# Four reductions in place of a minimum, a cast and a subtraction for the softmax shift rows

## The chip, the cores and the metric

The kernel runs on all 8 cores of one Trainium2 chip. The cores don't talk to each other: each computes 128 of the 1024 rows of the output, and each computes the keys and values of all 1024 rows for itself. The metric is the device time of the slowest core in microseconds. The kernel before takes 101.06 us, the median of 3 runs that lie between 100.65 and 101.24 us.

## What is computed

The reference is one transformer layer with adaptive normalisation, on x of shape 1 x 1024 x 256, in float32:

```
mod = silu(c) @ wmod, split into sa, ca, ga, sb, cb, gb
h = layernorm(x) * (1 + ca) + sa
q, k, v = split(h @ Wqkv + bqkv)          # 16 heads of 16, keys and values in 4 groups
scores = einsum(q, k) / 16
prob = softmax(scores)                    # over all 1024 keys
x = x + ga * ((prob @ v) @ Wout + bout)
h = layernorm(x) * (1 + cb) + sb
x = x + gb * moe(h)                       # 8 experts, 2 of them weighted per row
```

The softmax is where the change lies. The exponential needs the maximum of every row of scores subtracted first. The scores are large here, so this is needed for the result.

## The kernel before

The work is written by hand for each engine, in program order, with semaphores between engines. An engine runs its own list from top to bottom and waits where its list says so.

Each core has 128 queries, 16 heads in 4 groups u = 0 to 3 of 4 heads. The attention runs in two passes over the scores.

- The pass for the maxima: for each head n and each half of the keys, TensorE multiplies the 128 queries of the head with 512 keys into one of three PSUM banks (`half_scores`, L925), and VectorE reduces the 512 columns to the negated maximum (`half_max`, L668), written to `neg_half`. There are 32 such pairs. The bank ring is three deep, so TensorE waits when it is three ahead (`max_done`).
- The shift rows: when both halves of the heads of a group are reduced, `split_shift` takes the smaller of the two negated maxima (L702, into `neg_max`), rounds it to the reduced-precision matmul type fp32r (L706, column `hi` of `qx`), and stores what the rounding lost (L708, column `lo` of `qx`). Group 0 is done in two parts of 2 heads, the other three groups in one of 4 heads, so `split_shift` runs five times. TensorE then transposes the rows of `qx` into PSUM (`shift_rows`, L943), and ScalarE copies them as the operand `q_exp` (`shifted_queries`, L466). The key operand has rows of ones at these two places, so that the matmul subtracts the maximum by itself.
- The pass for the exponentials: TensorE multiplies 128 keys with the shifted queries of the heads of a group (`unit_scores`, L956), ScalarE takes the exponential from PSUM (L475), and TensorE multiplies the probabilities with the values (`values`, L971).

The order on TensorE is a table, `BETWEEN`: behind each `unit_scores` it lists which maxima matmuls, shift transposes, value matmuls and other small steps come next. The list is fixed, so a step that must wait holds all that stands behind it. VectorE's list has the 32 `half_max` in order, with `split_shift` behind heads 1, 3, 7, 11 and 15, then a small step `scale_b` (L722) behind head 3, the normalisation of the first group's output (L677, L679, L681) behind head 13, and later the rounding of some expert weights to fp32r (`gu_high`, L692).

Beside this, ScalarE rounds the first expert weights to fp32r (L489), and GpSimd subtracts the rounded from the unrounded weights (L368, two tensors read from SBUF, 512 columns), and works out the gates of the residuals (L376 to L393). Behind the attention come the output projection, the second normalisation, the router and the 8 experts. There TensorE runs almost without a gap.

Of the kernel before, what the change touches and what calls it, by code (L numbers as in the profile page):

```python
# [8 lines left out]
F32 = mybir.dt.float32  # L9
F32R = mybir.dt.float32r  # L10
ALU = mybir.AluOpType
ACT = mybir.ActivationFunctionType
AXIS_X = mybir.AxisListType.X
# [3 lines left out]
P = 128  # L17
# [5 lines left out]
H, G, HD = 16, 4, 16  # L23
# [12 lines left out]
HALVES = KT // HALF  # L36
# [5 lines left out]
MAX_BANKS = 3  # L42
# [36 lines left out]
def adaln_block(nc, first, x, wmod_a, wmod_b, wqkv, rows, wout, rwt, bgu, bdown, wgu, wdown, out):  # L79

    with ExitStack() as ctx:
        def sb(name, shape, dt=F32):
            return ctx.enter_context(nc.sbuf_tensor(name, shape, dt))
# [36 lines left out]
        def w_down(e):  # L120
# [31 lines left out]
        q_max, q_exp = (queries[:, i * G * HPG * P:(i + 1) * G * HPG * P].rearrange("p (g i t) -> p g i t", g=G, t=P)  # L152
                        for i in range(2))
        v_op = sb("v_op", [P, KT, G, VW])
        neg_half = sb("neg_half", [P, HALVES, H])
        neg_max = sb("neg_max", [P, H])
        probs = sb("probs", [P, PROB_BUFS, 4, BLK])
        attn_raw = sb("attn_raw", [P, 2, BLK])
        summed = sb("summed", [P, HPG, HD + 1])
# [37 lines left out]
        ps = ctx.enter_context(nc.psum_tensor("ps", [P, 8, BLK], F32))  # L197
# [24 lines left out]
        max_full, max_done, max_joined, shift_hi, shift_lo, misc_full, misc_free, q_exp_ready = map(  # L222
            sem, ("max_full", "max_done", "max_joined", "shift_hi", "shift_lo", "misc_full", "misc_free", "q_exp_ready"))
# [21 lines left out]
        def heads_of(u, part):  # L245

            return slice(part * HPG // 2, HPG if part else HPG // 2) if u == 0 else slice(0, HPG)
# [5 lines left out]
        def max_step(n, half):  # L253

            return HALF_FIRST * half + n if n < HALF_FIRST else HALVES * n + half

        def rows_of(g):

            return (g % 2) * (P // 2)
# [301 lines left out]
        def _(dve):  # L561
# [89 lines left out]
            for g in range(G):  # L651
                at = rows_of(g)
# [12 lines left out]
            def half_max(n, half):  # L665
                at = max_step(n, half)
                dve.wait_ge(max_full, at + 1)
                nc.vector.tensor_reduce(neg_half[:, half, n:n + 1], ps[:, at % MAX_BANKS, :], AXIS_X,  # L668
                                        ALU.max, negate=True).then_inc(max_done, 1)

            def normalise_heads(u):
# [22 lines left out]
            def split_shift(step, u, part):  # L694

                heads = heads_of(u, part)
                at = rows_of(u) + 2 * HD
                hi, lo = qx[:, u, heads, at:at + 1], qx[:, u, heads, at + 1:at + 2]
                n = slice(HPG * u + heads.start, HPG * u + heads.stop)
                minus_max = neg_max[:, n].rearrange("p (h a) -> p h a", a=1)  # L700
                dve.wait_ge(max_done, max_step(n.stop - 1, 1) + 1)
                nc.vector.tensor_tensor(neg_max[:, n], neg_half[:, 0, n], neg_half[:, 1, n], ALU.min).then_inc(max_joined, 1)  # L702
                dve.wait_ge(max_joined, step)

                dve.wait_ge(qx_full, u + 1)
                nc.vector.tensor_copy(hi, minus_max).then_inc(shift_hi, 1)  # L706
                dve.wait_ge(shift_hi, step)
                nc.vector.tensor_tensor(lo, minus_max, hi.bitcast(F32), ALU.subtract).then_inc(shift_lo, 1)  # L708

            for n in range(HALF_FIRST):  # L710
                half_max(n, 0)
            for n in range(H):
                if n >= HALF_FIRST:
                    half_max(n, 0)
                half_max(n, 1)
                if n == HPG // 2 - 1:
                    split_shift(1, 0, 0)
                if n % HPG == HPG - 1:
                    split_shift(n // HPG + 2, n // HPG, 1)
                if n == HPG - 1:  # L720
                    dve.wait_ge(misc_full, misc_count(("scale",)))
                    nc.vector.tensor_scalar(scale_b[:, :], ps[:, 7, 0:C], 1.0, None, ALU.add).then_inc(misc_free, 1)  # L722
                if n == 3 * HPG + 1:
                    normalise_heads(0)
# [99 lines left out]
        def _(pe):  # L824
# [107 lines left out]
            def misc_free_before(what):  # L932
                n = MISC.index(what)
                if n:
                    pe.wait_ge(misc_free, n)

            def shift_rows(u, part):
                misc_free_before(("shift", u, part))
                if u == 0:
                    pe.wait_ge(q_ready, 1)  # L940
                pe.wait_ge(shift_lo, u + 1 + (part if u == 0 else 1))
                for i in range(HPG)[heads_of(u, part)]:
                    last = nc.tensor.transpose(ps[:, 7, i * P:(i + 1) * P], qx[:, u, i, :].bitcast(F32), ident)  # L943
                last.then_inc(misc_full, 1)
# [63 lines left out]
            def gate_chunk(b, c):  # L1008
# [21 lines left out]
            query_rows_for_max(3)  # L1030
            half_scores(2, 1)
            shift_rows(0, 0)
            head_scores(3)
            gate_chunk(0, 0)
            steps = {"head": head_scores, "values": values, "shift": shift_rows, "norm": head_rows, "attnT": attention_rows,
                     "gate": gate_chunk, "scale": mod_b_scales, "residual": residual}
            order = [(u, kt, part) for u, part in BETWEEN for kt in range(KT)]
# [156 lines left out]
```

## Time and profile before

| | before |
|---|---|
| median of 3 runs | 101.06 us |
| the profiled execution, its own time | 101.68 us |
| its span on the slowest core (core 1), first to last instruction | 99.9 us |
| spans of the 8 cores | 97.5 to 99.9 us |
| TensorE matmul busy | 83.8 us, 84% |
| VectorE busy | 65.6 us, 66% |
| ScalarE busy | 48.7 us, 49% |
| GpSimd busy | 42.7 us, 43% |

The profiled execution took 1.8 us more than its span; that is launch and end, which the trace doesn't show. Its time is 0.6 us above the median of the runs. In the chain of work that ended last TensorE has 63%, VectorE 16%, DMA 9% and ScalarE 6%. The shares of the whole span hide the stages: up to about 27 us the core waits for its inputs and builds the keys, from 27 to 57 us the maxima pass and the exponentials pass run together, up to 66.6 us the exponentials pass runs alone, and from 75.4 us the experts run. A row of the timeline reads: start and duration in us, engine, line, operation, output and inputs with their shapes, and, in brackets, how long the engine stood idle ahead of it and who ended that. Instructions of the same kind that follow each other are merged, with their count.

### The profile page before, as it was taken

Reading aid. Unit: us, or ns where it says so; the run is one execution under the profiler, and the core shown is the slowest. Engines: PE = TensorE matmul, PEld = TensorE weight load, DVE = VectorE, ACT = ScalarE, POOL = GpSimd, SP = SyncE. Lnnn points to the kernel's source line nnn. Section 1 sums busy time; section 2 is a strip of 40 time slices with the busy share of each in tenths; the row PEclk is TensorE's granted clock in tenths of the full one; section 3 lists DMA queues with packets and bytes.
Section 4 is the critical chain, followed back from the end, with each engine's and each line's share of the span. In section 5 each row is a group of like instructions: output and inputs, shape, how many; then the busy total and the mean of one; then the engine's idle time right before and its main releaser. Section 6 shows DMA issues by size and latency. Waiting matters only on the chain.

```text
span 99.9 us, 1615 instructions; the slowest of 8 cores (97.5 to 99.9 us)
## 1 busy us (share of the span) xinstructions
PE 83.8 (84%) x525; PEld 63.8 (64%) x525; DVE 65.6 (66%) x165; ACT 48.7 (49%) x108; POOL 42.7 (43%) x46
## 2 busy tenths in 40 slices
PE   0750499999996959999799999995899999999970
PEld 0740499897985948465554544544798878688850
DVE  0240755779989899979999729397448496445321
ACT  5000222535565958989467898930132562338210
POOL 7320320799000573999999587969020000000000
PEclk9999555589999999999999999999999999999998
DMA  2789989947688400399000000000000000000001
GB/s 59 103 78 286 362 157 301 394 184 249 210 358 253 203 0 0 85 374 381 10 0 0 0 7 0 0 3 0 0 0 7 0 0 0 0 0 3 0 0 53
DMA packets 2648, 10.28 MB, mean 103 GB/s; under 512 B 440, under 2 KB 704, under 8 KB 1744
## 3 DMA queue, kind: packets, MB, share of 16 engines
q1 hardware_dynamic: 2640, 10.18, 32.8%
q8 instruction: 4, 0.07, 0.3%
q14 instruction: 4, 0.03, 0.1%
HBM read 10.05 MB, written 0.13 MB: 102 GB/s over the span
## 4 chain that ended last, share of the span: by engine, by line
PE 63%; DVE 16%; DMA 9%; ACT 6%; issue 2%; SPq 1%; DVEq 0%
DMA w_mod_a<-in_wmod_a 9%; PE ps L971 8%; PE ps L956 7%; DVE neg_half L668 7%; PE ps L1119 7%; PE ps L868 5%; PE ps L828 4%; PE ps L1101 4%; PE ps L1097 4%; PE ps L1096 4%; PE ps L925 3%; PE ps L834 2%; PE ps L981 2%; PE ps L943 2%; DVE qx L706 2%
## 5 line engine op out<-in xcount | busy, mean ns | idle before, releaser
L668 DVE TENSOR_REDUCE neg_half<-ps 128x1 f32<-128x512 f32 x32 | 20.4, 683 | 1.5 <-PE ps L925 1.2
L475 ACT ACTIVATE probs<-ps 128x512 f32<-128x512 f32 (+1 forms) x40 | 19.2, 521 | 3.4 <-PE ps L956 3.0
L956 PE MATMUL ps<-queries,keys 128*128 128x512 f32 (+1 forms) x40 | 15.3, 417 | 0.2 <-ACT probs L475 0.2
L925 PE MATMUL ps<-keys,queries 128*128 128x512 f32 x32 | 11.7, 424 | 1.1 <-DVE neg_half L668 1.1
L368 POOL TENSOR_TENSOR queries<-early,gu_high 128x512 fp32r<-128x512 f32 x8 | 10.8, 1374 | 3.3 <-DVE gu_high L692 3.3
L956 PEld LDWEIGHTS ps<-queries,keys 128*128 128x128 f32 x40 | 7.3, 188 | 6.0 <-issue 2.5
L834 PE MATMUL ps<-first_sb 128*128 128x128 f32 x48 | 8.4, 333 | 3.0 <-DMA first_sb<-in_first 3.0
L325 POOL TENSOR_TENSOR rstd<-var_eps,minus_half 128x2 f32<-128x2 f32 (+1 forms) x5 | 3.7, 735 | 15.1 <-DVE var_eps L571 15.1
L834 PEld LDWEIGHTS ps<-first_sb 128*128 128x128 f32 x48 | 7.8, 244 | 3.1 <-DMA first_sb<-in_first 3.0
L368 POOL TENSOR_TENSOR gu_low_own<-gu_first,gu_high 128x512 fp32r<-128x512 f32 x4 | 5.1, 1279 | 10.8 <-ACT gu_high L489 10.8
L971 PE MATMUL ps<-probs,v_op 128*32 128x256 f32 x128 | 9.6, 389 | 0.0
L828 PE MATMUL ps<-silu_rep,w_mod_a 128*128 128x1 f32 x16 | 3.5, 352 | 4.9 <-DMA w_mod_a<-in_wmod_a 4.9
L411 ACT ACTIVATE early<-x_sb,minus_mean,rstd 128x256 f32<-128x256 f32 x4 | 2.4, 600 | 9.7 <-DVE minus_mean L588 9.7
L925 PEld LDWEIGHTS ps<-keys,queries 128*128 128x128 f32 x32 | 5.8, 188 | 2.1 <-issue 1.6
L794 DVE SCALAR_TENSOR_TENSOR probs<-probs,ps 128x256 f32<-128x256 f32 x8 | 3.3, 418 | 5.3 <-ACT probs L532 5.3
L828 PEld LDWEIGHTS ps<-silu_rep,w_mod_a 128*128 128x128 f32 x16 | 3.5, 330 | 5.2 <-issue 5.2
L539 ACT COPY probs<-ps 128x256 f32<-128x256 f32 x8 | 3.0, 373 | 7.8 <-PE ps L1110 7.6
L1096 PE MATMUL ps<-gu_high,keys 128*128 128x512 f32 x16 | 6.4, 397 | 0.0
L564 DVE BATCH_NORM_STATS2 stats<-x_sb 128x6 f32<-128x256 f32 x8 | 3.0, 416 | 4.9 <-DMA x_sb<-in_x 4.9
L868 PE MATMUL ps<-w_qkv,early 128*128 128x128 f32 x32 | 5.4, 338 | 0.4 <-DVE early L595 0.2
L868 PEld LDWEIGHTS ps<-w_qkv,early 128*128 128x128 f32 x32 | 5.0, 249 | 1.1 <-ACT early L418 0.6
L971 PEld LDWEIGHTS ps<-probs,v_op 128*32 128x32 f32 x128 | 2.8, 108 | 4.0 <-ACT probs L475 2.1
(140 smaller groups left out, 177.6 us busy)
## 6 DMA issues: line engine op xcount, KB each, us to landing
early<-in_wgu SPq DMA_DIRECT2D x3, 1024.0 KB, 5.6
x_sb<-in_x SPq DMA_DIRECT2D x4, 256.0 KB, 8.8
w_mod_b<-in_wmod_b SPq DMA_DIRECT2D x1, 1024.0 KB, 10.8
gu_first<-in_wgu SPq DMA_DIRECT2D x1, 1024.0 KB, 13.0
w_mod_b<-in_wdown SPq DMA_DIRECT2D x1, 1024.0 KB, 6.2
gu_first<-in_wdown SPq DMA_DIRECT2D x1, 1024.0 KB, 7.2
w_mod_a<-in_wmod_a SPq DMA_DIRECT2D x1, 512.0 KB, 9.1
w_qkv<-in_wqkv SPq DMA_DIRECT2D x1, 384.0 KB, 8.2
```

The source lines that it names most:

```text
L368: nc.gpsimd.tensor_tensor(gu_low[e][:, c, :], w_gu[e // 2][:, e % 2, c, :], gu_high[:, e, c, :].bitcast(F32), ALU.subtract).then_inc(gu_lo, 1)
L475: nc.scalar.activation(probs[:, quad % PROB_BUFS, kt % 4, cols], ps[:, MAX_BANKS + n % SCORE_BANKS, cols], ACT.Exp, scale=1.0 / HD).then_i ...
L668: nc.vector.tensor_reduce(neg_half[:, half, n:n + 1], ps[:, at % MAX_BANKS, :], AXIS_X, ALU.max, negate=True).then_inc(max_done, 1)
L828: last = nc.tensor.matmul(col, w[:, c, at:at + P], silu_rep[:, c, 0:1], start=(c == 0), stop=(c == C - 1))
L834: nc.tensor.matmul(ps[:, bank, 0:P], ident, ident, start=True, stop=True)
L868: last = nc.tensor.matmul(ps[:, 4 + half, at:at + 2 * KV], hT[:, c, t * P:(t + 1) * P], w_qkv[:, c, D:QKV], start=(c == 0), stop=(c == C - 1))
L925: nc.tensor.matmul(ps[:, at % MAX_BANKS, :], q_max[:, g, i, :], k_op[:, g // 2, half * BLK:(half + 1) * BLK], start=True, stop=True).then_ ...
L956: nc.tensor.matmul(ps[:, MAX_BANKS + n % SCORE_BANKS, cols], k_op[:, u // 2, kt * P:(kt + 1) * P], q_exp[:, u, heads, :].rearrange("p i t ...
L971: last = nc.tensor.matmul(ps[j * VW:(j + 1) * VW, 6, cols], v_op[:, 4 * part + j, u, :], probs[:, quad % PROB_BUFS, j, cols], start=(part ...
L1096: nc.tensor.matmul(ps[:, bank, :], h2_high[:, c, :], gu_high[:, e, c, :], start=False, stop=False)
L1097: nc.tensor.matmul(ps[:, bank, :], h2_high[:, c, :], gu_low[e][:, c, :], start=False, stop=False)
L1119: last = nc.tensor.matmul(ps[:, 0, 0:D], actT[:, e % 2, c, :], w_down(e)[:, c, :], start=False, stop=(e == EXPERTS - 1 and c == IC - 1))
```

## The change

`split_shift` no longer takes the minimum with a two-tensor operation, copies it and subtracts. The four values it needs come from four reductions along the last axis:

1. the minimum of the two halves, into the first of two columns of a new tile `max_parts`;
2. the same minimum, negated on output and rounded to fp32r, into the second column;
3. the same minimum, rounded to fp32r, into `hi`;
4. the sum of the two columns of `max_parts`, into `lo`: the minimum less its rounded value.

For this, `neg_half` has its two halves side by side. The first three reductions stand without a wait between them; the fourth waits for the first two. TensorE, ahead of its transposes of `qx`, waits for `shift_hi` and `shift_lo` in place of `shift_lo` alone. The wait for `qx_full` stands ahead of the first operation and not behind it.

```diff
-        neg_half = sb("neg_half", [P, HALVES, H])
-        neg_max = sb("neg_max", [P, H])
+        neg_half = sb("neg_half", [P, H, HALVES])
+        max_parts = sb("max_parts", [P, H, 2])
...
-                nc.vector.tensor_reduce(neg_half[:, half, n:n + 1], ps[:, at % MAX_BANKS, :], AXIS_X,
+                nc.vector.tensor_reduce(neg_half[:, n, half:half + 1], ps[:, at % MAX_BANKS, :], AXIS_X,
                                         ALU.max, negate=True).then_inc(max_done, 1)
...
-                minus_max = neg_max[:, n].rearrange("p (h a) -> p h a", a=1)
                 dve.wait_ge(max_done, max_step(n.stop - 1, 1) + 1)
-                nc.vector.tensor_tensor(neg_max[:, n], neg_half[:, 0, n], neg_half[:, 1, n], ALU.min).then_inc(max_joined, 1)
-                dve.wait_ge(max_joined, step)
-
                 dve.wait_ge(qx_full, u + 1)
-                nc.vector.tensor_copy(hi, minus_max).then_inc(shift_hi, 1)
-                dve.wait_ge(shift_hi, step)
-                nc.vector.tensor_tensor(lo, minus_max, hi.bitcast(F32), ALU.subtract).then_inc(shift_lo, 1)
+                nc.vector.tensor_reduce(max_parts[:, n, 0:1], neg_half[:, n, :], AXIS_X, ALU.min).then_inc(max_joined, 1)
+                nc.vector.tensor_reduce(max_parts[:, n, 1:2].bitcast(F32R), neg_half[:, n, :], AXIS_X, ALU.min,
+                                        negate=True).then_inc(max_joined, 1)
+                nc.vector.tensor_reduce(hi, neg_half[:, n, :], AXIS_X, ALU.min).then_inc(shift_hi, 1)
+                dve.wait_ge(max_joined, 2 * step)
+                nc.vector.tensor_reduce(lo.bitcast(F32), max_parts[:, n, :], AXIS_X, ALU.add).then_inc(shift_lo, 1)
...
+                pe.wait_ge(shift_hi, u + 1 + (part if u == 0 else 1))
                 pe.wait_ge(shift_lo, u + 1 + (part if u == 0 else 1))
```

## Rows read from the trace of the kernel before

**Rows 1.** Windows view: PE, PEld, DVE, ACT, POOL busy, PE clock, DMA share, GB/s.
```profile
34.00:39.00 5.00, 3.91 (x24) 3.28 (x24) 4.79 (x10) 3.40 (x11) 3.27 (x3) 1.00 0.00 0
37.00:50.50 13.50, 12.42 (x80) 8.18 (x80) 12.57 (x24) 10.72 (x27) 11.40 (x10) 1.00 0.42 157
50.50:66.60 16.10, 16.01 (x138) 8.19 (x139) 11.67 (x27) 12.23 (x24) 12.76 (x11) 1.00 0.00 1
```

**Rows 2.** Waits of PE, 27 to 76 us: us in total, times, longest.
```profile
PE ps L943 <- DVE qx L708: 1.5, 2, 0.8
...
PE ps L925 <- DVE neg_half L668: 1.1, 1, 1.1
```

**Rows 3.** Timeline of VectorE, the second `split_shift` (heads 2 and 3).
```profile
34.05 0.74 DVE L702 TENSOR_TENSOR neg_max<-neg_half 128x2 f32<-128x2 f32 x1
34.82 1.21 DVE L706 CAST qx<-neg_max 128x2 fp32r<-128x2 f32 x1
36.06 0.16 DVE L708 TENSOR_TENSOR qx<-neg_max,qx 128x2 fp32r<-128x2 f32 x1
...
36.21 1.28 DVE L668 TENSOR_REDUCE neg_half<-ps 128x1 f32<-128x512 f32 x2
```

**Rows 4.** Timeline of GpSimd, the same stretch.
```profile
33.48 2.52 POOL L368 TENSOR_TENSOR gu_low_own<-gu_first,gu_high 128x512 fp32r<-128x512 f32 x2 [8.35 <-ACT gu_high L489]
```

**Rows 5.** Timeline of VectorE, the fourth `split_shift` (heads 8 to 11).
```profile
47.58 0.16 DVE L702 TENSOR_TENSOR neg_max<-neg_half 128x4 f32<-128x4 f32 x1
47.78 0.68 DVE L706 CAST qx<-neg_max 128x4 fp32r<-128x4 f32 x1
48.49 0.64 DVE L708 TENSOR_TENSOR qx<-neg_max,qx 128x4 fp32r<-128x4 f32 x1
```

**Rows 6.** Timeline of GpSimd, the same stretch.
```profile
47.69 1.42 POOL L389 TENSOR_TENSOR w_out<-w_out,gates 128x256 f32<-128x256 f32 x2
49.07 0.73 POOL L391 TENSOR_TENSOR x_sb<-rows_all,gates 128x256 f32<-128x256 f32 x1
```

**Rows 7.** Timeline of VectorE, the first `split_shift`, GpSimd idle.
```profile
31.27 0.16 DVE L702 TENSOR_TENSOR neg_max<-neg_half 128x2 f32<-128x2 f32 x1
...
31.67 0.16 DVE L708 TENSOR_TENSOR qx<-neg_max,qx 128x2 fp32r<-128x2 f32 x1
```

**Rows 8.** Timeline of VectorE and GpSimd, 50.4 to 53.2 us.
```profile
50.57 2.52 POOL L368 TENSOR_TENSOR gu_low_own<-early,gu_high 128x512 fp32r<-128x512 f32 x2
...
51.91 0.18 DVE L679 RECIPROCAL rden<-summed 128x4 f32<-128x4 f32 x1
52.12 1.04 DVE L681 TENSOR_TENSOR attn<-summed,rden 128x64 f32<-128x64 f32 x1
```

**Rows 9.** Timeline of VectorE in the router: reductions of SBUF operands.
```profile
75.64 0.16 DVE L767 TENSOR_REDUCE minus_top<-lg 128x1 f32<-128x8 f32 x1
75.72 0.21 DVE L768 TENSOR_TENSOR equal<-lg 128x64 f32<-128x64 f32 x1
...
76.62 0.22 DVE L773 TENSOR_REDUCE place<-larger 128x8 f32<-128x64 f32 x1
```

**Rows 10.** Timeline of TensorE at its stop behind the second `split_shift`.
```profile
35.56 0.39 PE L925 MATMUL ps<-keys,queries 128*128 128x512 f32 x1
37.04 0.47 PE L925 MATMUL ps<-keys,queries 128*128 128x512 f32 x1 [1.09 <-DVE neg_half L668]
```

**Rows 11.** Timeline of TensorE at its stop behind the fourth `split_shift`.
```profile
48.18 0.40 PE L956 MATMUL ps<-queries,keys 128*128 128x512 f32 x1
49.28 0.30 PE L943 MATMUL ps<-first_sb,qx 128*128 128x128 f32 x1 [0.71 <-DVE qx L708]
```

**Rows 12.** Chain that ended last: start, us, what; two matmuls back to back.
```profile
52.48 0.47 PE ps L925 x2
```

**Rows 13.** Timeline of ScalarE: its first step behind TensorE's stop.
```profile
37.88 0.37 ACT L466 CAST queries<-ps 128x256 fp32r<-128x256 f32 x1 [1.24 <-PE ps L943]
```

**Rows 14.** Chain that ended last: the tail of the attention.
```profile
68.64 1.30 DVE attn L681
```

## The prediction

> **What bounds the kernel now.** I read the granted clock and the spans of the cores first, then the table of stages, the waits of TensorE, the chain that ended last, and then the timelines around `split_shift`. The clock is full (1.00, the 2.4 GHz level) in every stage that the change touches [rows 1], so no time there is a matter of the clock. From 50.5 to 66.6 us TensorE is busy for 16.01 of 16.10 us: it is the bound, nothing can be gained inside that stage, and whatever reaches it earlier passes through it whole. From 37 to 50.5 us TensorE has 1.1 us of idle time and VectorE 0.9: the two run neck and neck, and a stall on VectorE shows as idle time on TensorE [rows 1].
>
> The waits say whose idle time it is. TensorE waits for VectorE in exactly three places of the maxima pass: twice ahead of the shift transposes (L943, 1.5 us together), once ahead of a maxima matmul whose bank isn't reduced yet (L925, 1.1 us) [rows 2]. These lie behind the first, second and fourth `split_shift`. Behind the third and fifth TensorE doesn't wait, so a shorter split there is worth nothing.
>
> The timelines say why VectorE is late. Undisturbed, the split is three operations of 0.16 to 0.17 us, 0.20 us from start to start, because each waits for the one before: 31.27 to 31.83, 0.56 us [rows 7]. The second split has the same shapes and takes from 34.05 to 36.22, 2.17 us: its minimum lasts 0.74 and its cast 1.21 [rows 3]. GpSimd runs two subtractions of 1.26 us each from 33.48 on, so one ends at about 34.74 and the other at about 36.00 [rows 4]. The minimum ends at 34.79 and the cast at 36.03: each of the two ends with one of GpSimd's instructions, so it stood until that one was over. The fourth split shows the same with other lengths: GpSimd's two multiplications end at about 48.40 and 49.11 [rows 6], the cast ends at 48.46 and the subtraction at 49.13 [rows 5]. The minimum ahead of them, at 47.58, started before GpSimd's first one and took 0.16. So 1.61 us of the second split (2.17 less 0.56) and 0.99 of the fourth (1.55 less 0.56) are waiting for GpSimd.
>
> **The change part by part.**
>
> The layout of `neg_half` moves no work: `half_max` writes one column as before. Zero, with no cover needed. `qx_full` ahead of the first operation: it counts transposes that TensorE has done before any of these splits matter. Zero too. TensorE's added wait for `shift_hi`: the third reduction is started ahead of the fourth, and TensorE waits for the fourth anyway. What stands behind this wait is TensorE's whole list, but it ends no later than the wait that was there.
>
> The four reductions. The trace has no reduction of two SBUF columns. The nearest are L767, 0.16 us for one output of 8 elements, and L773, 0.22 for 8 outputs of 8 [rows 9]; ours have 2 or 4 outputs of 2, and 4 or 8 elements, nearest to L767, so 0.16, with 0.22 as the other end. The start of an operation that waits for nothing lies 0.08 behind the start of the one before: L768 behind L767 [rows 9]; the reduction L668 at 36.21 starts 0.15 behind L708 with one small operation (`scale_b`) between them, two such steps [rows 3]. Where the next one waits, a start comes 0.04 behind an end (pitch 0.20, duration 0.16) [rows 7]. The new split is then: starts at 0, 0.08 and 0.16, the second ends at 0.24, the fourth starts at 0.28 and ends at 0.44, say 0.45. Undisturbed it is 0.11 shorter than the old one. With 0.22 for each it is 0.56, no gain; if they don't overlap at all it is three steps of 0.20 and 0.16, 0.76, a loss of 0.20.
>
> A page has a rule against this part. The rows show pitches of 0.08 us between operations of which the second waits for nothing [rows 9]. The Trainium skill, "VectorE: DVE Perf Modes", section "The DRAIN you can't avoid", says that the next VectorE operation doesn't start until the pipe is empty and that a semaphore between them costs nothing extra, and its rules for authors say to minimise the number of operations; by that the new split would be the 0.76 us above. The rows contradict it for short operations, and I go by the rows; it stands below as a rival.
>
> Do the reductions wait for GpSimd? No row has a reduction from SBUF beside a GpSimd operation. The nearest is L679, a reciprocal with one SBUF input and SBUF output, 128x4, at 51.91: it took 0.18 us in the middle of GpSimd's two-input subtractions, which ran from 50.57 to 53.09, and the two-tensor L681 right behind it stood until 53.16 [rows 8]. So it isn't SBUF as such: an operation of one input that is neither a cast nor a two-tensor one runs beside GpSimd. All four reductions have one input. I take no waiting; the other end is one GpSimd instruction for each reduction, priced as a rival below.
>
> The same rows stand in a page. The Trainium skill, "SBUF — State Buffer", section "Who interferes with whom", says that a casting copy in a two-port mode and an operation with two SBUF inputs contend with GpSimd for a shared port pair, for a whole instruction, and that a reduction on this chip never does. By this page the sum below stands as it is.
>
> Now the path, term by term.
>
> 1. First split. TensorE stood until it (the wait of 0.8 in [rows 2]), so its 0.11 goes on the path: 0.11 us, between 0.11 and -0.20.
>
> 2. Second split. TensorE did its last matmul at 35.56 and the next at 37.04, with 1.09 us of idle time [rows 10]. Without the stop the next would start one pitch later; back-to-back matmuls of this size take 0.47 for two, so 0.235 [rows 12]: 35.56 + 0.24 = 35.80, and the gain is 1.24. The record's idle time of 1.09 counts from the modelled end of the matmul and is the lower bound. What is late next: VectorE must have reduced head 4's first half by then. From the start of L708 at 36.06 [rows 3] over `scale_b` and that reduction to TensorE's start at 37.04 [rows 10] it is 0.98; the fourth reduction starts at 34.05 + 0.28 = 34.33, so TensorE is released at 35.31. That leaves 0.5 us of cover ahead of 35.80. ScalarE's copy L466 at 37.88 had been idle for 1.24 [rows 13] and can come earlier by just that much. Its next casts need weights from DMA; no DMA is running from 34 to 39 us [rows 1], so those have landed. I take 1.24.
>
> 3. Fourth split. TensorE did L956 at 48.18 and L943 at 49.28 with 0.71 idle [rows 11]. One pitch after 48.18 is 48.42: the gain is 0.86, at least 0.71. What is late next: the new split ends at 47.58 + 0.45 = 48.03, and 0.15 later (L708's end at 49.13 to L943 at 49.28) TensorE is released: 48.18, 0.24 ahead of 48.42. Here the cover is thin; a split of 0.76 would be late by 0.07.
>
> Third and fifth split: nothing, since TensorE doesn't wait behind them. GpSimd's list moves too, by about the 1.35 of terms 1 and 2, since it is fed by ScalarE's casts; it is only the stage from 50.5 on that sees it, where VectorE's work is hidden.
>
> Sum: 0.11 + 1.24 + 0.86 = 2.2 us; with no gain in the first split and the records' idle times 1.09 + 0.71 = 1.8. It is rigid downstream: TensorE is full up to 66.6 us, and the tail behind it depends on TensorE alone. Against the profiled execution the span goes from 99.9 to 97.7 and its time from 101.68 to 99.5; that execution lies 0.6 above the median, so against the median of 101.06 I predict 98.9 us.
>
> **The rivals.**
>
> *The gap is filled by the next wait.* Of the two large gains only one passes, because ScalarE or the three-bank ring takes over. For it: ScalarE's idle time of 1.24 equals the gain of term 2, and the fourth split's cover is only 0.24. Against: each of these is met by the numbers above. Price: term 2 or term 3 lost, a sum of 0.97 or 1.35, so 99.7 to 100.1 us.
>
> *The reductions wait for GpSimd too.* Then the second split's first reduction stands until about 34.8, the second until about 36.0, and the fourth ends at about 36.4, 0.15 later than before. In the fourth split the first is free as L702 was, the second stands until 48.4, the third until 49.1, and the fourth until GpSimd's L391 ends at 49.80 [rows 6], 0.67 later than before, all of it ahead of TensorE's list. With 0.11 from the first split that is 0.7 us slower: 101.8 us. It decides if one reduction of the fourth split lasts until the end of L391. L679 speaks against it [rows 8].
>
> *The reductions run one after the other*, at 0.20 from start to start. The first split then loses 0.20, the second still has its cover, the fourth gives 0.86 - 0.07 = 0.79: a sum of 1.24 + 0.79 - 0.20 = 1.8, 99.2 us. The pitches of 0.08 in [rows 9] speak against it. This is the case of the page on VectorE named above.
>
> *The change of phase frees the tail.* L681 at 68.64 stands for 1.3 us and is on the chain [rows 14]. If VectorE came 0.12 us earlier relative to GpSimd there, it would slip in ahead of GpSimd's instruction: 1.1 more, 97.8 us. Against: GpSimd's instructions there are released by VectorE's own casts, and both follow TensorE, so their distance should stay.
>
> *It doesn't do what it says*, since the stalls were something else (waits for semaphores, say) and stay with any operation: no change, 101.1.
>
> **How the numbers follow.** The forecast with its bounds, 98.5 to 99.4: 0.68. Reductions one after the other: 0.06. One gain filled: 0.12. The reductions wait: 0.06. The tail freed: 0.03. No change: 0.05. The range takes in the forecast's bounds, the spread of the runs before (0.3 either way) and most of the filled case: 98.3 to 100.1. A difference of 0.5% is about what a measurement of this kernel can tell from no change; faster by over that: 0.89, within it: 0.05, slower: 0.06.
>
> **What would show it.** In the profile after, the reductions of `split_shift` should last 0.16 to 0.2 us in all five places, also under GpSimd's instructions; those of the first three should start 0.08 apart. TensorE's idle time of 1.09 ahead of L925 and of 0.71 ahead of L943 should be gone, and 0.8 ahead of the first L943 be 0.7. L681 in the tail should still last 1.3. I am wrong if a reduction lasts until a GpSimd instruction ends, or if TensorE shows a new wait of 0.5 us or more between 35 and 50 us.

## The result, and the profile after

The changed kernel takes 98.54 us, the median of 4 runs (98.21 to 98.94), and the kernel before 101.08 us (100.65 to 101.24): 2.5 us less, a ratio of 0.976 with a 95% interval of 0.973 to 0.979. A second set of runs gave 98.66 against 100.92, ratio 0.978 (0.976 to 0.980). Each kernel below is compared by its ratio to the runs of the kernel before on its own chip.

The profiled execution of the changed kernel took 98.94 us, with a span of 97.2 us on its slowest core, core 2. The second `split_shift` on the timeline of VectorE answers to [rows 3]:

```profile
33.49 0.16 DVE L702 TENSOR_REDUCE max_parts<-neg_half 128x2 f32<-128x4 f32 x1
33.56 0.15 DVE L703 TENSOR_REDUCE max_parts<-neg_half 128x2 fp32r<-128x4 f32 x1
33.62 0.15 DVE L705 TENSOR_REDUCE qx<-neg_half 128x2 fp32r<-128x4 f32 x1
33.74 0.16 DVE L707 TENSOR_REDUCE qx<-max_parts 128x2 f32<-128x4 f32 x1
...
45.68 0.16 DVE L702 TENSOR_REDUCE max_parts<-neg_half 128x4 f32<-128x8 f32 x1
45.76 0.15 DVE L703 TENSOR_REDUCE max_parts<-neg_half 128x4 fp32r<-128x8 f32 x1
45.83 0.15 DVE L705 TENSOR_REDUCE qx<-neg_half 128x4 fp32r<-128x8 f32 x1
45.94 0.16 DVE L707 TENSOR_REDUCE qx<-max_parts 128x4 f32<-128x8 f32 x1
```

The first four lines are the second split, the last four the fourth. GpSimd works beside both, as before:

```profile
32.93 2.52 POOL L368 TENSOR_TENSOR gu_low_own<-gu_first,gu_high 128x512 fp32r<-128x512 f32 x2 [7.92 <-ACT gu_high L489]
...
45.81 1.43 POOL L389 TENSOR_TENSOR w_out<-w_out,gates 128x256 f32<-128x256 f32 x2
```

The whole second split lies inside GpSimd's two subtractions (32.93 to 35.45), and no reduction lasts longer than 0.16 us. In the fourth split the last two start after GpSimd's multiplication has begun at 45.81, and last 0.15 and 0.16 where the cast and the subtraction took 0.68 and 0.64 [rows 5]. The splits take 0.41 and 0.42 us, where they took 2.17 and 1.55. In all five splits the reductions last 0.15 to 0.17 us.

The waits of TensorE answer to [rows 2]:

```profile
PE ps L987 <- DVE attn L681: 1.3, 1, 1.3
PE ps L943 <- DVE qx L707: 0.7, 1, 0.7
```

L943 now waits once, behind the first split, for 0.7 us. The wait of 1.1 us ahead of the maxima matmul (now L924) is gone. From 34 to 39 us TensorE is busy all the time, where it was for 3.91 of 5 us [rows 1]:

```profile
34.00:39.00 5.00, 5.00 (x29) 4.21 (x27) 4.58 (x9) 4.64 (x14) 3.94 (x4) 1.00 0.01 3
```

To see where the time went without the spread of the input transfers, I cut each core's span at four marks on VectorE: the start of the first operation of the first, the second and the fourth split, and the start of the last group's sums (L677 with 128x68 outputs, at 67.95 on core 1 before, 65.16 on core 2 after). The medians of the 8 cores of one profiled execution, in us:

| stretch | before | after | gained | predicted |
|---|---|---|---|---|
| first split to second split | 2.77 | 2.63 | 0.14 | 0.11 |
| second to fourth split | 13.53 | 12.20 | 1.33 | 1.24 |
| fourth split to the last sums | 20.37 | 19.47 | 0.90 | 0.86 |
| last sums to the end | 31.9 | 32.0 | -0.1 | 0 |
| sum | | | 2.3 | 2.2 |

Except for single cores at 0.07 to 0.1 from the rest, the 8 cores agree in the first three stretches to within about 0.05 us, so this table resolves effects that the times of whole runs don't. It accounts for 2.3 us; the 2.5 of the first set of runs is the time of whole executions (the second set gave 2.3). The times of the slowest core spread more because the first split starts between 27.98 and 30.86 us on the cores of one execution, which no edit here touches.

### The profile page after: what moved, and what is told of

Read it like the earlier page. It is cut to its first block, busy times and chain, and to the rows that moved or that the text cites. A ratio compares the mean times of both kernels' runs of the same rounds, so it can differ in the third digit from the quotient of the medians.

```text
span 97.2 us, 1621 instructions; the slowest of 8 cores (94.3 to 97.2 us)
## 1 busy us (share of the span) xinstructions
PE 82.9 (85%) x525; PEld 63.4 (65%) x525; DVE 62.9 (65%) x170; ACT 48.6 (50%) x108; POOL 42.8 (44%) x46
## 4 chain that ended last, share of the span: by engine, by line
PE 67%; DVE 11%; DMA 9%; ACT 7%; issue 2%; SPq 1%; DVEq 0%
PE ps L956 9%; DMA w_mod_a<-in_wmod_a 9%; PE ps L971 9%; PE ps L1119 7%; PE ps L924 5%; PE ps L827 4%; PE ps L1096 4%; PE ps L1097 4%; PE ps L1101 4%; PE ps L867 3%; PE ps L857 3%; DVE neg_half L668 3%; PE ps L833 2%; PE ps L981 2%; ACT probs L475 2%; DVE qx L654 2%
## 5 line engine op out<-in xcount | busy, mean ns | idle before, releaser
L924 PE MATMUL ps<-keys,queries 128*128 128x512 f32 x32 | 11.5, 421 | 0.3 <-ACT queries L438 0.3
L924 PEld LDWEIGHTS ps<-keys,queries 128*128 128x128 f32 x32 | 5.8, 188 | 1.0 <-issue 0.5
L692 DVE CAST gu_high<-early 128x512 fp32r<-128x512 f32 x8 | 5.5, 736 | 0.0
L867 PEld LDWEIGHTS ps<-w_qkv,early 128*128 128x128 f32 x32 | 4.5, 224 | 1.1 <-ACT early L418 0.6
```

Source lines behind the costliest of these rows:

```text
L692: nc.vector.tensor_copy(gu_high[:, e, c, :], w_gu[e // 2][:, e % 2, c, :]).then_inc(gu_hi_dve, 1)
L867: last = nc.tensor.matmul(ps[:, 4 + half, at:at + 2 * KV], hT[:, c, t * P:(t + 1) * P], w_qkv[:, c, D:QKV], start=(c == 0), stop=(c == C - 1))
L924: nc.tensor.matmul(ps[:, at % MAX_BANKS, :], q_max[:, g, i, :], k_op[:, g // 2, half * BLK:(half + 1) * BLK], start=True, stop=True).then_ ...
```

## The experiments

**The layout and the waits alone.** All of the change but the operations.

```diff
-        neg_half = sb("neg_half", [P, HALVES, H])
+        neg_half = sb("neg_half", [P, H, HALVES])
...
-                nc.vector.tensor_tensor(neg_max[:, n], neg_half[:, 0, n], neg_half[:, 1, n], ALU.min).then_inc(max_joined, 1)
+                dve.wait_ge(qx_full, u + 1)
+                nc.vector.tensor_tensor(neg_max[:, n], neg_half[:, n, 0], neg_half[:, n, 1], ALU.min).then_inc(max_joined, 1)
...
+                pe.wait_ge(shift_hi, u + 1 + (part if u == 0 else 1))
                 pe.wait_ge(shift_lo, u + 1 + (part if u == 0 else 1))
```

> The operations of before (minimum, cast, subtraction) with all the rest of the change: the two halves of neg_half side by side, the wait for qx_full first, TensorE's wait for shift_hi. Theory (the gain comes from operations that no longer wait for GpSimd): no change, ratio 0.998 to 1.002, and the same 0.74 / 1.21 / 0.68 / 0.64 us operations as before. Rival (the layout or the order of waits gives a part of the gain): ratio under 0.996.

Measured: 101.09 us, ratio 1.001 (0.997 to 1.004). The stretches are those of before: 2.77, 13.52, 20.38. In the fourth split the cast and the subtraction last 0.69 and 0.65 as before. The layout and the waits give nothing; the operations do.

**One operation at a time.** On top of the layout, the minimum, the cast, or both are made reductions, and each operation still waits for the one before it.

```diff
-                nc.vector.tensor_tensor(neg_max[:, n], neg_half[:, n, 0], neg_half[:, n, 1], ALU.min).then_inc(max_joined, 1)
+                nc.vector.tensor_reduce(minus_max, neg_half[:, n, :], AXIS_X, ALU.min).then_inc(max_joined, 1)
...
-                nc.vector.tensor_copy(hi, minus_max).then_inc(shift_hi, 1)
+                nc.vector.tensor_reduce(hi, neg_half[:, n, :], AXIS_X, ALU.min).then_inc(shift_hi, 1)
```

The first pair is the kernel of the minimum, the second that of the cast, both together the third.

> Only the minimum is a reduction; cast and subtraction stay. Theory: taking one waiting operation away does not take the wait away, as the next one stands in its place. Second split: the minimum is free (0.16), the cast then waits for GpSimd's first subtraction (ends 0.7 behind the split's start) and the subtraction for the second (ends 1.95 behind it), so the split ends 0.2 us earlier than before; fourth split as before. 0.2 us in all, 100.9. Rival (each operation is slow by itself, whatever lies beside it): 0.6 us, 100.5.

> Only the cast is a reduction; minimum and subtraction stay. Theory: second split: the minimum waits for GpSimd's first subtraction, the reduction is free, the subtraction waits for GpSimd's second: 0.2 us earlier than before. Fourth split: minimum and reduction free, the subtraction waits only for GpSimd's first multiplication: 0.7 us earlier. 0.9 us in all, 100.2. Rival (each operation is slow by itself): 1.04 and 0.51 of the cast gone, 1.5 us, 99.5.

> Minimum and cast are reductions, the subtraction stays; three operations, each waiting for the one before, as in the kernel before. Theory: in the second split only the subtraction waits, for GpSimd's first subtraction, and the split ends 1.4 us earlier than before, which TensorE sees in full (1.3); in the fourth the subtraction waits for GpSimd's first multiplication, 0.7 earlier. 2.0 us in all, 99.0. Rival (the subtraction then waits for all that GpSimd has queued, as much as all three did): 100.9.

| kernel | second to fourth split | fourth split to last sums | time, ratio (interval) |
|---|---|---|---|
| minimum | 13.33 | 20.37 | 100.78, 0.998 (0.995 to 1.002) |
| cast | 13.33 | 19.71 | 100.3, 0.992 (0.989 to 0.996) |
| both | 12.21 | 19.70 | 99.04, 0.980 (0.976 to 0.985) |

The second split of the first kernel, of the second, and of the third, each on the timeline of VectorE:

```profile
33.07 0.16 DVE L703 TENSOR_REDUCE neg_max<-neg_half 128x2 f32<-128x4 f32 x1
33.26 0.56 DVE L706 CAST qx<-neg_max 128x2 fp32r<-128x2 f32 x1
33.86 1.19 DVE L708 TENSOR_TENSOR qx<-neg_max,qx 128x2 fp32r<-128x2 f32 x1
```

```profile
33.34 0.74 DVE L703 TENSOR_TENSOR neg_max<-neg_half 128x2 f32<-128x2 f32 x1
34.11 0.16 DVE L706 TENSOR_REDUCE qx<-neg_half 128x2 fp32r<-128x4 f32 x1
34.31 1.01 DVE L708 TENSOR_TENSOR qx<-neg_max,qx 128x2 fp32r<-128x2 f32 x1
```

```profile
33.49 0.16 DVE L703 TENSOR_REDUCE neg_max<-neg_half 128x2 f32<-128x4 f32 x1
33.69 0.16 DVE L706 TENSOR_REDUCE qx<-neg_half 128x2 fp32r<-128x4 f32 x1
33.88 0.35 DVE L708 TENSOR_TENSOR qx<-neg_max,qx 128x2 fp32r<-128x2 f32 x1
```

The subtraction, which took 0.16 us in [rows 3], takes 1.19 and 1.01 once the operation ahead of it is free: the wait moves down the list. At the second split only the count of the operations that can wait matters: with three or two of them it ends behind GpSimd's second subtraction, with one behind its first. So each half of the change alone gives only 0.2 us there, while both together give 1.3. At the fourth split, where the minimum of before already ran free ahead of GpSimd's multiplications, the minimum as a reduction gives nothing and the cast as a reduction 0.66 us, alone or with the minimum. The rival of a fixed cost per operation (100.5 for the minimum, 99.5 for the cast) falls on the stretches: 0.20 and 0.20 us where it asks for 0.58 and 1.04.

**GpSimd's side.** VectorE's list is that of before; GpSimd's first two subtractions work on one column.

```diff
-                nc.gpsimd.tensor_tensor(gu_low[e][:, c, :], w_gu[e // 2][:, e % 2, c, :], gu_high[:, e, c, :].bitcast(F32),
+                w = 1 if i < 2 else 2 * INNER
+                nc.gpsimd.tensor_tensor(gu_low[e][:, c, 0:w], w_gu[e // 2][:, e % 2, c, 0:w], gu_high[:, e, c, 0:w].bitcast(F32),
```

> The kernel before, VectorE's list untouched, with GpSimd's first two subtractions made on one column and not 512 (the low parts of the first expert's weights are left out, a memset fills them). Theory: the second split is undisturbed (0.56 us), its term is gained without any change to its operations: 1.3 us, 99.7; the fourth split still waits 1.0 us. Rival (the stalls are waits for semaphores or for TensorE, not for GpSimd): no change, 101.1.

Measured: 99.79 us, ratio 0.988 (0.986 to 0.991). The second to the fourth split takes 12.21 us as in the changed kernel, the fourth split to the last sums 20.38 as in the kernel before. Second and fourth split of this kernel on the timeline of VectorE:

```profile
33.70 0.16 DVE L706 TENSOR_TENSOR neg_max<-neg_half 128x2 f32<-128x2 f32 x1
33.90 0.17 DVE L710 CAST qx<-neg_max 128x2 fp32r<-128x2 f32 x1
34.10 0.16 DVE L712 TENSOR_TENSOR qx<-neg_max,qx 128x2 fp32r<-128x2 f32 x1
...
46.11 0.72 DVE L710 CAST qx<-neg_max 128x4 fp32r<-128x4 f32 x1
46.86 0.64 DVE L712 TENSOR_TENSOR qx<-neg_max,qx 128x4 fp32r<-128x4 f32 x1
```

This shows the cause from the other end: with GpSimd's two operations short, the old three need no change. The stalls are waits for GpSimd.

**What kind of GpSimd operation.** VectorE's list is again that of before; GpSimd's first two subtractions and its two multiplications by the gate read one tensor and a constant.

```diff
+                if i < 2:
+                    nc.gpsimd.tensor_scalar(gu_low[e][:, c, :], w_gu[e // 2][:, e % 2, c, :], 1.0, None,
+                                            ALU.subtract).then_inc(gu_lo, 1)
+                    return
...
-                nc.gpsimd.tensor_tensor(w_out[:, c, :], w_out[:, c, :], gates[:, 0, :], ALU.mult).then_inc(wout_gated, 1)
+                nc.gpsimd.tensor_scalar(w_out[:, c, :], w_out[:, c, :], 1.0, None, ALU.mult).then_inc(wout_gated, 1)
```

> The kernel before, VectorE's list untouched, with GpSimd's first two subtractions and its two multiplications by the gate made as operations of one tensor and a constant, on the same 512 and 256 columns (so the low parts of the first expert's weights and the gating of the output projection are left out). Theory A (only a GpSimd operation that reads two tensors holds VectorE up; in the trace of before the cast at 41.59 us and the subtraction at 41.80 us took 0.17 us each inside GpSimd's one-tensor operation of 40.93 to 42.87): both splits undisturbed, 2.2 us less, 98.9. Theory B (any GpSimd operation that reads SBUF holds up a cast and a two-input operation, for its whole length): stalls as before or longer, 101 or more.

Measured: 99.39 us, ratio 0.984 (0.981 to 0.987), between the two. Second to fourth split: 12.22 us, the full gain. Fourth split to last sums: 19.94, half of it. The timelines of this kernel, GpSimd first, then VectorE in the splits two, four and five:

```profile
32.91 2.96 POOL L369 TENSOR_SCALAR gu_low_own<-gu_first 128x512 fp32r<-128x512 f32 x2 [8.01 <-ACT gu_high L493]
...
45.79 1.67 POOL L393 TENSOR_SCALAR w_out<-w_out 128x256 f32<-128x256 f32 x2
...
51.39 2.58 POOL L372 TENSOR_TENSOR queries<-early,gu_high 128x512 fp32r<-128x512 f32 x2
```

```profile
33.65 0.17 DVE L710 CAST qx<-neg_max 128x2 fp32r<-128x2 f32 x1
33.85 0.17 DVE L712 TENSOR_TENSOR qx<-neg_max,qx 128x2 fp32r<-128x2 f32 x1
...
45.86 0.36 DVE L710 CAST qx<-neg_max 128x4 fp32r<-128x4 f32 x1
46.25 0.17 DVE L712 TENSOR_TENSOR qx<-neg_max,qx 128x4 fp32r<-128x4 f32 x1
...
53.04 0.95 DVE L706 TENSOR_TENSOR neg_max<-neg_half 128x4 f32<-128x4 f32 x1
```

Inside GpSimd's one-tensor operation of 32.91 to 35.87, two of 1.48 us each, the cast and the subtraction take 0.17 us each. So such an operation doesn't hold VectorE for its whole length. The cast at 45.86, which starts 0.07 behind the start of another one, takes 0.19 more; it ends well before that GpSimd operation does. A second such hold is in the third split, whose minimum runs beside a one-tensor operation that this run leaves as it was:

```profile
39.02 1.94 POOL L380 TENSOR_SCALAR w_mod_a<-gates_raw 128x512 f32<-128x512 f32 x1
39.40 0.25 DVE L706 TENSOR_TENSOR neg_max<-neg_half 128x4 f32<-128x4 f32 x1
```

It starts 0.38 behind GpSimd's start and takes 0.25 where the same minimum takes 0.16 elsewhere; the kernel before has it too (0.24 at 41.31), and as a reduction it takes 0.16 (the kernel of the minimum, at 40.13). On all 8 cores of this run the cast and the minimum are held in this way, and the operations that start 0.54 us or more behind the start of the one-tensor operation take 0.16 to 0.17. So what parts the cases is how soon behind GpSimd's start they begin; why there is a hold at all is open. The Trainium skill, "SBUF — State Buffer", section "Who interferes with whom", says that a VectorE instruction with two SBUF inputs contends with a GpSimd instruction that reads SBUF, and a cast in a 2-port mode with GpSimd, and that the later of the two is blocked for the whole instruction of the other. For GpSimd's operations of two tensors the runs agree with it. For those of one tensor the rows above don't, the subtraction at 33.85 with its two SBUF inputs above all, and the measurement decides.

The gain at the fourth split and behind it is 0.47 us short of the changed kernel's. The held cast is the small part: the transposes of the fourth split start 0.90 us behind the start of the split, in place of 0.82 (medians of 8 cores). The larger part is a new wait. The minimum of the fifth split, at 53.04, now starts inside GpSimd's two-tensor subtractions and lasts until 53.99, and TensorE stands ahead of its transposes at 54.54. From the transposes of the fourth split to those of the fifth it takes 7.99 us, in place of 7.62. In the kernel before this split fell into a pause of GpSimd. With the gains of the earlier splits VectorE had come to it sooner.

**The old operations in the fifth split alone.** That last finding speaks against a step of the prediction, so I tried it on the changed kernel.

```diff
+                if u == G - 1:
+                    minus_max = max_parts[:, n, 0:1]
+                    nc.vector.tensor_tensor(minus_max, neg_half[:, n, 0:1], neg_half[:, n, 1:2], ALU.min).then_inc(max_joined, 1)
+                    dve.wait_ge(max_joined, 2 * step - 1)
+                    nc.vector.tensor_copy(hi, minus_max).then_inc(shift_hi, 1)
+                    dve.wait_ge(shift_hi, step)
+                    nc.vector.tensor_tensor(lo, minus_max, hi.bitcast(F32), ALU.subtract).then_inc(shift_lo, 1)
+                    return
```

> The changed kernel with the old three operations in the fifth split alone. In the trace of the changed kernel this split starts at 52.97 us, inside GpSimd's subtractions (51.18 to 53.75), and TensorE's transposes behind it start at 54.14. Theory A (with the gains of the second and fourth split VectorE runs earlier against GpSimd, so the old operations would now wait here): the minimum lasts until 53.75, the subtraction ends at 54.17, TensorE is released at 54.32, 0.2 us late; from the fourth split to the last group's sums 19.65 us in place of 19.47, 98.7 to 98.9. Theory B, that of the prediction (the fifth split is worth nothing): 19.47 us, equal to the changed kernel, 98.5 to 98.7.

Measured: from the fourth split to the last sums 19.67 to 19.70 us on the 8 cores, 0.2 us more than the changed kernel's 19.47; 98.88 us, ratio 0.978 (0.976 to 0.980). The time alone doesn't part the theories (the second set of runs of the changed kernel has the same ratio), the stretch does.

```profile
50.78 2.57 POOL L368 TENSOR_TENSOR queries<-early,gu_high 128x512 fp32r<-128x512 f32 x2
...
52.53 0.84 DVE L704 TENSOR_TENSOR max_parts<-neg_half 128x4 f32<-128x4 f32 x1
53.41 0.17 DVE L706 CAST qx<-max_parts 128x4 fp32r<-128x4 f32 x1
53.61 0.17 DVE L708 TENSOR_TENSOR qx<-max_parts,qx 128x4 fp32r<-128x4 f32 x1
...
53.93 0.63 PE L951 MATMUL ps<-first_sb,qx 128*128 128x128 f32 x4
```

The minimum waits 0.68 us, until GpSimd's second subtraction is over, and TensorE's transposes start 1.40 us behind the start of the split, where the changed kernel has 1.17. The fifth split is worth 0.2 us in the changed kernel, though it was worth nothing in the kernel before.

**A wait between each two reductions.** The changed kernel again, as base, and the same with waits.

```diff
+                dve.wait_ge(max_joined, 2 * step - 1)
                 nc.vector.tensor_reduce(max_parts[:, n, 1:2].bitcast(F32R), neg_half[:, n, :], AXIS_X, ALU.min,
                                         negate=True).then_inc(max_joined, 1)
-                nc.vector.tensor_reduce(hi, neg_half[:, n, :], AXIS_X, ALU.min).then_inc(shift_hi, 1)
                 dve.wait_ge(max_joined, 2 * step)
+                nc.vector.tensor_reduce(hi, neg_half[:, n, :], AXIS_X, ALU.min).then_inc(shift_hi, 1)
+                dve.wait_ge(shift_hi, step)
```

> The changed kernel again, on the chip and in the rounds of the three below, as their base. 98.5 us, ratio 0.975.

> The changed kernel with a wait between each two of the four reductions. Theory (reductions that don't wait for each other start 0.08 us apart, and this is worth 0.14 us at the first split): the split lasts 0.76 us in place of 0.42; 0.34 at the first split, nothing at the second (cover of 0.5 us), 0.1 at the fourth: 0.4 us slower than the changed kernel, 98.9. Rival (VectorE empties its pipe between operations anyway, a wait costs nothing): 98.5, equal to the changed kernel.

Measured: base 98.66 us, ratio 0.978 (0.976 to 0.980); with waits 99.09 us, 0.983 (0.980 to 0.985), 0.43 us more. First to second split 2.95 in place of 2.62, second to fourth 12.20 in both, fourth to the last sums 19.57 in place of 19.47. Its first split on the timeline of VectorE:

```profile
30.61 0.16 DVE L702 TENSOR_REDUCE max_parts<-neg_half 128x2 f32<-128x4 f32 x1
30.80 0.16 DVE L704 TENSOR_REDUCE max_parts<-neg_half 128x2 fp32r<-128x4 f32 x1
30.99 0.16 DVE L707 TENSOR_REDUCE qx<-neg_half 128x2 fp32r<-128x4 f32 x1
31.18 0.16 DVE L709 TENSOR_REDUCE qx<-max_parts 128x2 f32<-128x4 f32 x1
```

The starts lie 0.19 us apart, where they lie 0.06 to 0.08 apart without the waits; the cost stands at the first split (0.33), is covered at the second and shows at the fourth by 0.10. The Trainium skill, "VectorE: DVE Perf Modes", section "The DRAIN you can't avoid", says of copies in a chain that the semaphore costs nothing extra, and also that "A next op that is not held starts earlier". The trace agrees with the second: without waits the reductions start 0.06 to 0.08 us apart. The first doesn't carry over to operations as short as these, where the waits cost 0.43 us.

**The tail, for a faster version.** The same mechanism sat unchanged in the tail: L681 multiplies two SBUF tensors beside GpSimd and lasts 1.28 us at 65.85, and TensorE waits 1.3 us for it (L987 in the waits above). For the last group, the sums go to PSUM.

```diff
-                nc.vector.tensor_reduce(summed[:, :, :], parts[:, :, 0:HD + 1, :], AXIS_X, ALU.add).then_inc(misc_free, 1)
+                to = ps[:, 1, 0:HPG * (HD + 1)].rearrange("p (h w) -> p h w", h=HPG) if u == G - 1 else summed
+                nc.vector.tensor_reduce(to[:, :, :], parts[:, :, 0:HD + 1, :], AXIS_X, ALU.add).then_inc(misc_free, 1)
```

> The changed kernel, and for the last group only, the sums of normalise_heads are written to PSUM and not to SBUF, so that the multiplication L681 of the tail has one SBUF input. Theory (two SBUF inputs wait for GpSimd): L681 lasts 0.25 us and not 1.28, 1.0 us less on the path: 97.5. Rival (the wait is of the output or of any SBUF access): L681 still 1.28, 98.5.

Measured: 97.59 us, ratio 0.968 (0.965 to 0.971), 1.07 us less than the changed kernel in the same set of runs. Its tail:

```profile
64.90 0.45 DVE L678 TENSOR_REDUCE ps<-ps 128x68 f32<-128x272 f32 x1 [0.46 <-PE ps L982]
65.38 0.18 DVE L680 RECIPROCAL rden<-ps 128x4 f32<-128x4 f32 x1
65.60 0.22 DVE L682 TENSOR_TENSOR attn<-ps,rden 128x64 f32<-128x64 f32 x1
```

GpSimd's subtractions still run there (64.12 to 66.79). A two-tensor operation with one operand in PSUM and one in SBUF doesn't wait for them: 0.22 us and not 1.28. The stretch from the last sums to the end falls from 32.0 to 31.0. This version beats both kernels.

## Why the prediction held, and where it didn't

**The time.** Predicted 98.9 in a range of 98.3 to 100.1, measured 98.54 and 98.66 in the two sets. By stretches the gain is 2.3 us, where the sum had 2.2: three terms came out 0.03, 0.09 and 0.04 too small, and 0.1 is lost behind the last sums.

**The cause of the long operations.** Waits for GpSimd: shown from both ends, by the reductions that don't wait and by the short GpSimd operations beside the old list.

**The reductions don't wait for GpSimd**, taken from the reciprocal in [rows 8]: right, in the second, fourth and fifth split. The rival of 101.8 us is out. So is the one that the change does nothing.

**The first split.** 0.11 predicted, 0.14 measured. The pitch was taken as 0.08, and the new split as 0.45; it is 0.06 to 0.08, and 0.42. The serial rival is out: with the waits put in, its 0.76 us are there (0.73) and cost 0.43 us. The rule of the page on VectorE that the prediction set beside this rival was quoted short: the same section of the Trainium skill adds that a next operation that isn't held starts earlier, which is what the trace shows.

**The second split.** 1.24 predicted, 1.33 measured; the records' idle time of 1.09, the lower bound, was too low. The stop was costed to the start of the next matmul. Behind that start there is 0.09 more. In the kernel before the transposes L943 start at 37.47, 0.43 behind the matmul at 37.04 that ended the stop; in the changed kernel:

```profile
35.00 0.63 PE L924 MATMUL ps<-keys,queries 128*128 128x512 f32 x2
...
35.58 0.38 PE L943 MATMUL ps<-first_sb,qx 128*128 128x128 f32 x2
```

The second of the two starts one pitch behind 35.00, at 35.24, and the transposes 0.34 behind it.

**The fourth split.** 0.86 predicted, 0.90 measured. The difference is of the same kind: behind its stop, TensorE goes on from the transposes at 49.28 [rows 11] to the next matmul in 0.39 us, and without the stop in 0.35.

```profile
49.67 0.70 PE L925 MATMUL ps<-keys,queries 128*128 128x512 f32 x2
...
46.52 0.60 PE L943 MATMUL ps<-first_sb,qx 128*128 128x128 f32 x4
46.87 0.71 PE L924 MATMUL ps<-keys,queries 128*128 128x512 f32 x2
```

The first line is of the kernel before, the other two of the changed one. That the first instructions after a stop follow each other more slowly holds through the experiments. At the second split it is 0.42 to 0.44 us on every core of the four kernels that stop there (before, layout, minimum, cast), and 0.34 in the median of those that don't (one pitch of 0.24 taken off, as above). Behind the transposes of the fourth split it is 0.37 to 0.39 wherever TensorE waited ahead of them and 0.35 or 0.36 where it didn't; at the fifth it is 0.38 or 0.39 only in the two kernels in which TensorE waits there (GpSimd's one-tensor operations, the old operations in the fifth split). What in TensorE takes this time is open.

**ScalarE and the ring of banks take nothing over**, as argued: the cover named for the second split (0.5 us) held even with a split of 0.73 us. The thin one at the fourth (0.24) showed as such: with that split it cost 0.10, where 0.07 was worked out; the other 0.03 is the slower start behind a stop.

**The step that failed: the fifth split is worth nothing.** The prediction took the third and the fifth split as nothing, since TensorE doesn't wait behind them, and said that the stage from 50.5 us on hides VectorE's work. It named a cover for the second and the fourth split, but none for the fifth. The trace of before has one:

```profile
53.04 2.58 POOL L368 TENSOR_TENSOR queries<-early,gu_high 128x512 fp32r<-128x512 f32 x2
...
55.77 0.16 DVE L702 TENSOR_TENSOR neg_max<-neg_half 128x4 f32<-128x4 f32 x1
...
56.93 0.60 PE L943 MATMUL ps<-first_sb,qx 128*128 128x128 f32 x4
```

The transposes start 1.16 us behind the split, and TensorE is released about 0.15 behind its end, so the split may last 1.0 us. Undisturbed it has 0.57, and in the kernel before it falls into a pause of GpSimd. But counted from the first split, the fifth split comes 2.4 us earlier in the changed kernel (22.1 us behind it in place of 24.5), and GpSimd's subtractions ahead of it only 1.5 us earlier (17.8 in place of 19.3), so the split now lies inside them. The old operations there last 1.25 us, and cost 0.2, shown by the run with only them put back. In the kernel of the cast the fifth split was disturbed too (its minimum lasts 0.58), but the split lasts 0.98, inside the cover, and costs nothing. The sum wasn't touched, since the change makes this split immune too; it would have been wrong for a change that cured only the second and the fourth, and the run with GpSimd's one-tensor operations is such a case. For the third split the step held: with its old operations still there, the kernel with the short GpSimd operations takes 12.21 us from the second to the fourth split, against 12.20.

**The tail stays.** L681 still lasts 1.28, and its distance to GpSimd is kept, as predicted; the rival of 97.8 us is out. The stretch behind the last sums is 0.1 us longer in the changed kernel, in both its profiled executions. The two other kernels with the tile `max_parts` and the same tail have it too (32.0 us, the waits and the old fifth split), and none of the kernels with `neg_max` has (31.9). Its cause is open.

## What to carry to other kernels

When a small VectorE operation lasts many times its usual length, compare its end with the ends of GpSimd's instructions: if they coincide, it is most likely waiting, which a run with GpSimd's instruction shortened can show. The cure is to make every operation of that short chain one that doesn't wait (a reduction, or an operand in PSUM), for with one cured the next takes over the wait. Look for the same operation form elsewhere on the chain, here in the tail it was worth another 1.07 us in one line. And after a gain, look again at the places that didn't matter: the two engines meet at other times. For each of them work out how late it may become before the next engine stands, here 1.0 us at the fifth split, and not only that nobody stands there now.

## What was unexpected

A cast and a two-input subtraction on VectorE ran at 0.17 us each in the middle of GpSimd operations of one tensor and a constant (1.48 us each on 128x512), though GpSimd's subtractions of two tensors held the same operations up to their end. Only operations that started soon behind the start of such a GpSimd operation took longer: a cast 0.07 us behind it 0.36, a minimum 0.38 behind it 0.25.

And TensorE's matmuls right behind a stop follow each other 0.03 to 0.09 us more slowly than in a running stream, so a stop costs a little more than its length from start to start: the one at the second split was worth 1.33 us, with 1.24 counted to the start of the next matmul.
